# A language-model tower (attention, then a mixture of experts): last slots by one-hot products, one block, down product four tiles behind up

**Trace summary.** The page is one execution under the profiler, slowest core; times in us unless marked ns, Lnnn a source line. Parts: engine busy times, 40 slices in busy tenths (PEclk is TensorE's granted clock), DMA queues, the critical chain, the costliest instruction groups (busy, mean ns, idle before and its releaser), DMA issues. The chain is left out here.

```text
span 918.0 us, 16662 instructions
## 1 busy us (share of the span) xinstructions
PE 761.0 (83%) x5175; PEld 294.6 (32%) x5225; DVE 522.5 (57%) x1613; ACT 546.1 (59%) x510; POOL 360.5 (39%) x309
## 2 busy tenths in 40 slices
PE   3499996988899899989988994058999999999991
PEld 2132221222222222222222221024555555555551
DVE  6734573557776657675656467733555555555540
ACT  0368995899999999999999993112222222222220
POOL 7660030321431133133311344334666666675752
PEclk9589996899999999999999997579999999999996
DMA  1030103012101110111011114146889889898872
GB/s 38 1 90 2 35 12 35 13 36 70 46 13 36 47 47 13 59 47 47 14 35 47 48 34 120 44 90 122 155 152 154 159 156 160 154 160 152 157 122 38
DMA packets 144722, 67.98 MB, mean 74 GB/s; under 512 B 118182, under 2 KB 140344, under 8 KB 144654
## 3 DMA queue, kind: packets, MB, share of 16 engines
q1 hardware_dynamic: 128494, 49.60, 23.8%
q0 software_dynamic: 16160, 17.55, 12.8%
HBM read 22.52 MB, written 17.57 MB: 44 GB/s over the span
## 5 line engine op out<-in xcount | busy, mean ns | idle before, releaser
L701 ACT ACTIVATE shared<-PS 128x1536 f32<-128x1536 f32 x342 | 467.9, 1476 | 57.2 <-PE PS L335 47.7
L347 PE MATMUL PS<-shared,va 128*32 128x512 f32 x2048 | 279.8, 619 | 3.4 <-DVE room L1141 3.1
L586 POOL DMA_INDIRECT slots<-pair_no,room x64 | 63.3, 990 | 385.4 <-DVE room L827 370.8
L1368 PE MATMUL PS<-w_p,room 128*128 x782 | 188.9, 385 | 14.7 <-DMA room<-room 13.0
L335 PE MATMUL PS<-room,ak 32*128 32x512 bf16 x1024 | 132.3, 393 | 50.9 <-ACT shared L701 43.1
L1404 ACT ACTIVATE shared<-PS 128x512 f32<-128x512 f32 x68 | 40.6, 597 | 164.8 <-PE PS L1368 164.8
L1432 DVE SCALAR_TENSOR_TENSOR shared<-shared,room,PS 128x512 f32<-128x512 f32 x68 | 50.8, 748 | 137.0 <-ACT shared L1404 137.0
L1335 POOL DMA_INDIRECT out<-room,idx_tok x68 | 112.5, 1654 | 34.4 <-issue 19.0
L1377 PE MATMUL PS<-shared,room 128*128 x816 | 102.8, 276 | 20.6 <-issue 13.4
L1368 PEld LDWEIGHTS PS<-w_p,room 128*128 128x128 f16 x816 | 80.9, 99 | 98.0 <-issue 18.2
L1319 POOL DMA_INDIRECT room<-xrows,idx_tok x68 | 71.8, 1055 | 101.2 <-PE PS L1368 76.5
(11 more groups left out here) (257 smaller groups left out, 602.6 us busy)
## 6 DMA issues: line engine op xcount, KB each, us to landing
room<-w SPq DMA_DIRECT2D x24, 512.0 KB, 4.6
xrows<-room SPq DMA_DIRECT2D x16, 258.0 KB, 3.0
out<-room SPq DMA_DIRECT2D x16, 256.0 KB
room<-room SPq DMA_TRANSPOSE x204, 3.5
room<-xrows,idx_tok POOLq DMA_INDIRECT x68, 3.2
out<-room,idx_tok POOLq DMA_INDIRECT x68
slots<-pair_no,room POOLq DMA_INDIRECT x64, 6.4
xT<-xT SPq DMA_DIRECT2D x3, 256.0 KB, 5.8
```

The costliest lines, as they stand in the source:

```text
L347: last = pe.matmul(PS[32 * slot:32 * slot + 32, ACC, :], g.va[:, KT * (grp // HG) + kt, c, :], prob[:, (4 * quad + slot) % (RING * WIDE), ...
L586: pool.indirect_dma_start(g.slots, bass.IndirectOffsetOnAxis(pos_i[:, grp % 2, 2 * k + kk:2 * k + kk + 1].bitcast(U32), 0), g.pair_no[:, t ...
L701: act.activation(prob[:, at:at + n, :].rearrange("p n q -> p (n q)"), PS[:, buf:buf + n, :].rearrange("p c q -> p (c q)"), ACT.Exp).then_i ...
L1368: last = pe.matmul(PS[:, up_bank(k) + half, :], xsT[:, k, 2 * a + c, :], g.w13_p[:, w, c, ds(e, 1), FF * half:FF * half + FF].rearrange("p ...
```

**Starting point.**

| | before |
|---|---|
| time, median of 3 | 930.94 us |
| the profiled execution | 920.17 us, span 918.0 us |
| TensorE matmul busy | 761.0 us (83%) |
| VectorE busy | 522.5 us (57%) |
| ScalarE busy | 546.1 us (59%) |
| GpSimd busy | 360.5 us (39%) |
| TensorE busy and clock, 560 to 580 us | 4.11 of 20 us, clock 0.55 |
| TensorE busy and clock, 580 to 600 us | 0.67 of 20 us, clock 0.50 |
| TensorE busy and clock, 700 to 800 us | 95.24 of 100 us, clock 1.00 |
| DMA share, 700 to 800 us | 0.88 |

**Computes.**

```python
h = softmax(coeff_weight[x]) @ (base + lang_bias) * sqrt(256) + lang_bias[2] * 0.1    # x: (4, 1024), D 256
p = heads(layernorm(h) @ Wv.T + bv)                       # q = k = v = p, 16 heads of 16
h = h + (softmax(p @ p.T / sqrt(16)) @ p) @ Wo.T + bo
n = layernorm(h)
topk_logits, topk_idx = top_k(n @ moe_router, 2)          # 8 experts
w = softmax(topk_logits)
# per expert, over the tokens that chose it:
gate, up = split(n_sorted @ moe_w13[e], 2)                # 256 -> 2 x 512
out_dispatch = (silu(gate) * up) @ moe_w2[e]              # 512 -> 256
h = h.at[token_ids_sort].add(out_dispatch * w_sort[:, None])
```

**Change tried.** The last group of tokens no longer goes through the table in DRAM: VectorE writes one-hot rows of its slots (row and tile), and TensorE adds their products to the turned table. The table is read as soon as the tiles are counted. The two blocks become one, so that each engine goes on to the experts when its own conditions hold. ScalarE does part of the normalising of the last group, ranks and places of the group before it move ahead, and two pieces of weights are split later. In the experts, down runs four tiles behind up, the two halves of the hidden rows are turned in one DMA transpose, and the last tile's hidden rows are turned in TensorE. Twelve matmuls of 512 columns, whose result nobody reads, are put ahead of the first up product.

```diff
+        def last_residuals():
+            for kk in range(2):
+                t = tile_of(LAST, kk)
+                pe.matmul(PS[:, kk, 0:DE], g.xT[0:XROWS, P * t:P * t + P], g.resid[:], start=True, stop=False)
+
+        def last_rows():
+            pe.wait_ge(z_placed, LAST + 1)
+            for kk in range(2):
+                t = tile_of(LAST, kk)
+                pe.matmul(PS[:, kk, 0:DE], z_blk[:, LAST % 2, kk, :], g.pair[:, t % KT, :], start=False, stop=True).then_inc(h_mm, 1)
+
+        def slot_table():
+            pe.wait_ge(hot_ready, 1)
+            for k in range(4):
+                pe.matmul(PS[:, 0, 0:ECOLS], row_hot[:, k, :], tile_hot[:, k, :], start=k == 0, stop=False)
+            pe.wait_ge(table_copied, 1)
+            pe.matmul(PS[:, 0, 0:ECOLS], table_f[:], g.ident[:, 0:ECOLS], start=False, stop=True).then_inc(table_turned, 1)
...
-                if at in (5, 7):
-                    tile_rows(grp - 1, int(at == 7))
+                if at in (5, 6 if grp == LAST else 7):
+                    tile_rows(grp - 1, int(at > 5))
...
-            if at == 14 and grp >= 1:
+            if at == (10 if grp == LAST else 14) and grp >= 1:
...
-        fold(GROUPS - 1)
-        turn(GROUPS - 1)
-        tile_rows(GROUPS - 1, 0)
-        tile_rows(GROUPS - 1, 1)
-        rank(GROUPS - 1)
+        last_residuals()
+        fold(LAST)
+        turn(LAST)
+        last_rows()
+        rank(LAST)
+        slot_table()
         pe.wait_ge(near_ready, 1)
-        pe.matmul(PS[0:1, 1, 0:1], near_p[:], g.ones[:, 0:1], start=True, stop=True).then_inc(near_mm, 1)
-        pe.wait_ge(table_copied, 1)
-        pe.transpose(PS[:, 0, 0:P], table_f[:], g.ident[:]).then_inc(table_turned, 1)
+        pe.matmul(PS[0:1, 5, 0:1], near_p[:], g.ones[:, 0:1], start=True, stop=True).then_inc(near_mm, 1)
+        for n in range(12):
+            pe.matmul(PS[:, 0, :], g.ones_b[:], g.ak[:, 0:512], start=True, stop=True)
...
-        note(GROUPS - 1)
-        for n in range(BESIDE + WB, len(pieces)):
-            low(n)
         pool.wait_ge(row_ready, 1)
         for k in range(2):
-            pool.wait_ge(noted[k], 64 * (GROUPS // 2))
+            pool.wait_ge(noted[k], 64 * ((GROUPS - k) // 2))
         pool.indirect_dma_start(table_s[:], None, g.table,
                                 bass.IndirectOffsetOnAxis(row[:].bitcast(U32), 0),
                                 bounds_check=TROWS - 1, oob_is_err=True).then_inc(table_in, 16)
+        pool.wait_ge(idx_ready, 1)
+        for k in range(2):
+            pool.wait_ge(h_stored[k], 16 * (GROUPS // 2))
+            pool.wait_ge(x_stored[k], 16 * (GROUPS // 2))
+
+    def lows_left(pool):
+        for n in range(BESIDE + WB, len(pieces)):
+            pool.wait_ge(w_hi, n + 1)
+            pool.tensor_tensor(pieces[n][2], raw(n), pieces[n][1], ALU.subtract).then_inc(w_lo, 1)
...
-        for n in range(BESIDE, len(pieces)):
+        for n in range(BESIDE, BESIDE + WB):
             high(n)
-        gap_exp(GROUPS - 1)
+        act.wait_ge(scaled, 1)
+        for kk in range(2):
+            last = act.activation(xn[:, kk, :], h1s[:, LAST % 2, kk, 0:D], ACT.Identity, bias=mean[:, kk:kk + 1], scale=rstd[:, kk:kk + 1])
+        last.then_inc(halved, 1)
+        act.wait_ge(halved, 1)
+        act.copy(rows_h[:, LAST % 2, :, 0:D], xn[:]).then_inc(halved, 1)
+        gap_exp(LAST)
+        act.activation(g.warm[0:1, 0:1], g.ident[0:1, 0:1], ACT.Silu)
+        for n in range(BESIDE + WB, len(pieces)):
+            high(n)
...
+        def last_rows():
+            dve.wait_ge(halved, 2)
+            dve.tensor_tensor(rows_h[:, LAST % 2, :, D:2 * D], xn[:], rows_h[:, LAST % 2, :, 0:D], ALU.subtract)
+
+        def last_slots():
+            link(dve.tensor_scalar(at_row_i[:], pos_i[:, LAST % 2, :], P - 1, None, ALU.bitwise_and))
+            dve.tensor_copy(at_row[:], at_row_i[:])
+            firsts = prod[:].rearrange("p k (t e) -> p (k t) e", e=E)
+            link(dve.tensor_tensor(firsts, picked[:], first[3][:].unsqueeze(1).to_broadcast([P, 4, E]), ALU.mult))
+            link(dve.reduce_sum(at_tile[:], firsts, X))
+            link(dve.tensor_tensor(at_tile[:], at_tile[:], apart_f[:], ALU.add))
+            for k in range(4):
+                dve.tensor_scalar(row_hot[:, k, :], g.iota_r[:], at_row[:, k:k + 1], None, ALU.is_equal)
+                hot = dve.tensor_scalar(tile_hot[:, k, :], g.iota_r[:, 0:ECOLS], at_tile[:, k:k + 1],
+                                        late_no[:, k // 2, k % 2:k % 2 + 1], ALU.is_equal, ALU.mult)
+            hot.then_inc(hot_ready, 1)
+
+        def rows_cleared():
+            t = tile_of(LAST, 0)
+            dve.tensor_scalar(late_no[:], g.pair_no[:, t:t + 2, :].rearrange("p t k -> p k t"), float(-4 * T), None, ALU.add)
+            dve.memset(first_rows, 0.0).then_inc(zeroed, 1)
...
-        def flags_out():
+        def experts_of_tiles():
             link(dve.tensor_tensor(te_f[:], g.iota_r[0:1, 0:ECOLS].unsqueeze(1).to_broadcast([1, E - 1, ECOLS]),
                                    first[3][0:1, 1:E].unsqueeze(2).to_broadcast([1, E - 1, ECOLS]), ALU.is_ge))
             link(dve.tensor_reduce(te_sum[:, 1:ECOLS + 1], te_f[:].rearrange("p e t -> p t e"), X, ALU.add))
-            dve.tensor_copy(g.tile_expert[:, 1:ECOLS + 1], te_sum[:, 1:ECOLS + 1])
             dve.tensor_copy(g.tile_expert[:, 0:1], te_sum[:, 1:2])
+            dve.tensor_copy(g.tile_expert[:, 1:ECOLS + 1], te_sum[:, 1:ECOLS + 1]).then_inc(flags_ready, 1)
+
+        def flags_out():
             dve.wait_ge(near_mm, 1)
             link(dve.tensor_scalar(flags[:, 0:1], first[2][0:1, E - 1:E], float(USUAL), None, ALU.is_gt))
-            link(dve.tensor_tensor(flags[:, 1:2], flags[:, 0:1], PS[0:1, 1, 0:1], ALU.add))
-            dve.tensor_scalar(g.more[:], flags[:, 1:2], 1.0, None, ALU.min)
+            link(dve.tensor_tensor(flags[:, 1:2], flags[:, 0:1], PS[0:1, 5, 0:1], ALU.add))
+            dve.tensor_scalar(g.more[:], flags[:, 1:2], 1.0, None, ALU.min).then_inc(flags_ready, 1)
+
+        def slots_out():
+            dve.wait_ge(table_turned, 1)
+            link(dve.tensor_tensor(slot_i[:], PS[:, 0, 0:ECOLS], g.spare_row[:], ALU.min))
+            dve.tensor_scalar(g.idx_tok[:], slot_i[:], 1, None, ALU.logical_shift_right).then_inc(idx_ready, 1)
+            link(dve.tensor_scalar(second_i[:], slot_i[:], 1, None, ALU.bitwise_and))
+            dve.tensor_copy(g.second[:], second_i[:])
...
-            if grp == GROUPS - 1:
+            if grp == LAST:
+                rank_read_out(grp - 1)
+                places_out(grp - 1)
                 normalise(grp - 1)
-                normal_rows(grp - 1)
...
-        last = GROUPS - 1
-        places_out(last - 1)
-        fold_out(last)
-        place_blocks(last)
-        copy_rows(last, 0)
-        copy_rows(last, 1)
-        choose(last)
-        weigh(last - 1)
-        rank_read_out(last)
-        places_out(last)
+        normal_rows(LAST - 1)
+        fold_out(LAST)
+        place_blocks(LAST)
+        copy_rows(LAST, 0)
+        copy_rows(LAST, 1)
+        choose(LAST)
+        weigh(LAST - 1)
+        rank_read_out(LAST)
         tiles_out()
-        normalise(last)
-        normal_rows(last)
-        weigh(last)
+        normalise(LAST)
+        places_out(LAST)
+        last_rows()
+        weigh(LAST)
+        last_slots()
+        dve.wait_ge(table_in, 16)
+        dve.tensor_copy(table_f[:], table_s[:]).then_inc(table_copied, 1)
+        experts_of_tiles()
+        slots_out()
         near_out()
         flags_out()
-        dve.wait_ge(table_in, 16)
-        dve.tensor_copy(table_f[:], table_s[:]).then_inc(table_copied, 1)
-        dve.wait_ge(table_turned, 1)
-        link(dve.tensor_tensor(slot_i[:], PS[:, 0, 0:ECOLS], g.spare_row[:], ALU.min))
-        dve.tensor_scalar(g.idx_tok[:], slot_i[:], 1, None, ALU.logical_shift_right)
-        link(dve.tensor_scalar(second_i[:], slot_i[:], 1, None, ALU.bitwise_and))
-        link(dve.tensor_copy(g.second[:], second_i[:]))
-
-    return sync, gpsimd, vector, scalar, tensor
+
+    return sync, gpsimd, lows_left, vector, scalar, tensor
...
         def turn_hidden(k, j):
-            sp.wait_ge(split_step, j + 1)
-            sp.sem_inc(sp_step, 1)
-            sp.dma_start_transpose(hidT[:, k, 0:4], halves[:, k, 0]).then_inc(hT_in[k], 16)
             sp.wait_ge(hid_split, j + 1)
             sp.sem_inc(sp_step, 1)
-            sp.dma_start_transpose(hidT[:, k, 4:8], halves[:, k, 1]).then_inc(hT_in[k], 16)
+            sp.dma_start_transpose(hidT[:, k], halves[:, k].rearrange("p a f -> p (a f)")).then_inc(hT_in[k], 16)
 
         def body(i, last):
             for k in range(XBUF):
-                turn_hidden(k, i * XBUF + k)
                 if not last:
+                    turn_hidden(k, i * XBUF + k)
                     turn_x(k, i + 1)
+                elif k < XBUF - 1:
+                    turn_hidden(k, i * XBUF + k)
...
+        lows_left(pool)
...
```

(127 more changed lines are left out.)

4 lines of the change are left out of this document (2 added, 2 removed).

**After the run.** Change in run time: -3.2%.

The kernel after took 898.2 us (median of four runs, 894.8 to 899.8) against 928.7 us for the kernel before (median of four runs, 925.6 to 952.6): a ratio of 0.968, 95% interval 0.963 to 0.973. The run of 952.6 us was in a slower state and is left out of the ratio; without it the median before is 926.4 us. That is 28 to 30 us less. The profiled execution took 899.81 us, its span is 897.9 us against 918.0.

The account below looks back on a forecast made before the run. The prediction took three places on the path that sets the end: the handover from attention to experts (17 us), the steady tiles (9) and the end (4). Their sum, 30 us, makes 931 into 901 us, between 887 and 914.

Parts of the forecast that it names:

- its first part: Between attention and experts: down 0 starts near 603 us in place of 618.10, with four ups done; together 17 us.
- 15 and 2.7 us: Between attention and experts: down 0 comes 15 us earlier, and one up product ahead is worth 2.7 us.
- The notes of the last group: Before the first gather: one-hot products take the four notes off the path, so the table's read starts some 12 us earlier.
- VectorE's chain: Between attention and experts: after the change VectorE's own chain sets the first gather, put at about 586 us.
- The block's end: Between attention and experts: the block's end comes before the first gather and goes with the change; no size of its own.
- The twelve matmuls: Ahead of the first up: about 5 us in the time of gather and transpose, costing little; ups run at full clock.
- one tile more of slack and one transpose fewer: Steady part of the experts: hidden rows come back hardly before down wants them; the cure wins 9 us.
- 3.99 us: Steady part of the experts: time of a tile where nothing is late, against a mean of 4.24 us.
- its 16 us: Steady part, down 0 to down 65: the loss from late tiles, of which part should be won back.
- The DMA share of 0.88: Steady part of the experts: the DMA share may keep the rest of the 16 us from being won back.
- The end: Last tile: down 67 waits 4.26 us for its transpose and runs at half clock; turning in TensorE saves about 4 us.

**Why the time came out where the prediction put it, and which steps of it were off.**

**The main cause.** The kernel became 28 to 30 us faster (898.2 us against 928.7, or 926.4 without the slowest run) because three stretches became shorter. From the last sums of attention, copied by VectorE, to the first down product of the experts ("down 0") it was 61.1 us and is 48.1: 13.0 us less, with one up product more done in it (2.6 us). A tile of the experts takes 4.08 us in place of 4.25, which is 10.5 us from down 0 to down 63. And the end became 3.9 us shorter. These add up to 30.0 us. The forecast was 17, 9 and 4 us, and 901 us in all. (The terms of its first part, 15 and 2.7 us, make 17.7; they were put down as 17.) So each stretch was right to some 2 us, though the shares inside the first two were not as the prediction had them. That the sum comes so near is in part luck, as attention itself ended later than before and was not in the sum (below). Against 922.3 us for the kernel before in another round, two variants of the kernel after whose handover was 2.2 and 2.5 us longer took 895.7 and 895.9 us, 26 to 27 us less.

**The notes of the last group: the step that missed.** The prediction held that the four notes of the last group, the wait for them and the table's read came before the first gather, and that one-hot products would let the read start some 12 us earlier. The read did: it came 17.3 us after the last sums in place of 29.1. What missed is what that would be worth. With the last group noted in DRAM again the table was read 10.3 us later, but the gather came 2.2 us and down 0 2.5 us later. VectorE's own chain (choosing, ranking, counting, normalising) runs beside the notes, and in the kernel before it ended last, as its timeline shows:

```profile
591.57 0.14 DVE L864 TENSOR_SCALAR more<-room 1x1 int32<-1x1 f32 x1
...
591.64 0.20 DVE L1159 CAST room<-room 128x128 f32<-128x128 int32 x1
...
592.69 0.20 DVE L1162 TENSOR_SCALAR idx_tok<-room 128x74 int32<-128x74 int32 x1
```

VectorE went straight from its flags (L864) to the copy of the table (L1159), without a wait. The wait of GpSimd for a DMA was real, and had little on the path behind it. The prediction named VectorE's chain as what sets the gather after the change; it already set it before.

**The block's end: named, and given no price.** With attention and experts in two blocks again, all else as after, the first gather came at 38.5 us in place of 30.5 and down 0 at 57.8 in place of 48.1. Without the twelve matmuls as well it was 38.4 and 57.9. So one block is worth 8.0 us at the gather and 9.7 at down 0, the largest single part of the handover. It is more than the engines' meeting: no engine may go on to the experts until VectorE has finished work that the first gather doesn't need (2.8 us of flags), and from there 6.2 us pass. Part of this is the order of the kernel after, which puts the flags behind the list of tokens; in the kernel before the gather came 5.6 us behind the list, in the kernel after 0.95 us, which is 4.6 of the 11.0 us that the gather gained. The other 6.4 us are VectorE's: its list is ready at 29.5 us in place of 35.9.

**VectorE's chain.** In the kernel before, an operation on 128x4 elements took 3.39 us and one on 128x2 elements 4.85 us while GpSimd split pieces of weights, and each ended when GpSimd's did (570.2 and 582.0 us); the same two take 0.17 and 0.16 us in the kernel after. With the last two pieces split in the gap in the kernel after, an operation of 0.19 us took 2.06, and down 0 came 2.7 us later. The Trainium skill says, in "SBUF — State Buffer", section "SBUF: two separate sides", that GpSimd and some VectorE operations (those in a two-port mode, or with two inputs in SBUF) share one pair of ports, locked for the whole instruction by whichever starts first. The traces agree, with operations that stand until GpSimd's ends, though the one of 4.85 us started 0.6 us ahead of GpSimd's and stood through two of them. The change lost some of this again. It moved the normalised rows of the group before last ahead of the last group's fold, where GpSimd splits the other pieces; timeline of the kernel after:

```profile
567.98 4.52 POOL L611 TENSOR_TENSOR shared<-room,shared 128x1024 bf16<-128x1024 f32 x2 [2.36 <-ACT shared L712]
...
568.29 2.23 DVE L850 CAST room<-room 128x512 f16<-128x512 f32 x1
...
570.56 2.49 DVE L851 TENSOR_TENSOR room<-room 128x512 f16<-128x512 f32 x1
...
572.97 0.34 DVE L781 RECIPROCAL room<-PS 128x32 f32<-128x32 f32 x1
```

These two operations took 1.1 us together in the kernel before. The fold was ready at 568.8 us and read at 572.97. The 3.6 us that they stood are more than the 2.1 us by which down 0 came behind the forecast (48.1 us for 46); that the one made the other was read from the trace and not tried.

The parts that were undone don't simply add up. The block and the twelve matmuls together give 9.8 us at down 0, the one-hot products 2.5 and the weights 2.7: 15.0 us, against 15.6 for the whole change (13.0, and 2.6 for the up product more). What the new order on VectorE and ScalarE's part of the normalising give was not tried alone.

**The twelve matmuls.** The forecast was that they cost little and let the ups run at full clock. Without them the first up came at the same time (36.9 us) and down 0 at 50.3 in place of 48.1, so they give 2.2 us. With two blocks they gave next to nothing (57.8 against 57.9 us), since TensorE was idle for 7.9 us behind them and the first up ran at half clock again. The Trainium skill ("TensorE: Matmul & The Clock Gate", section "Part 1: The HAM clock gate") has the clock at 1.2 GHz when idle and 2.4 GHz when busy; the traces agree, with a matmul of 512 columns every 0.43 us in these twelve, and ups of 0.22 us behind them.

**The steady part: the size right, the reason half right.** The forecast put 9 us on one tile more of slack and one transpose fewer, and the stretch from down 0 to down 63 gained 10.5. How the two share it was not said. With down three tiles behind up and one transpose for the hidden rows a tile took 4.237 us; with four tiles and two transposes 4.189; with both changes 4.078; with neither (before) 4.248. So the single transpose alone gives nothing, and the slack alone about a third. There are two limits of nearly the same length. The first is SyncE's queue: three transposes keep it busy for 4.12 us of each tile, and with slack but two transposes for the hidden rows the chain of waits ran through it for 63%. The second is the way of the hidden rows from up to down: at three tiles behind TensorE waits ahead of down, mostly 0.2 to 0.7 us.

Some 4 of the 10.5 us are of another kind. The kernel before has one wait ahead of down of 2.3 us, with 3.4 us at half clock behind it, and two tiles there took 12.0 us in place of 8.2. Each of the two variants with only one of the changes has exactly one such place, and none of the six traces with both changes has one. What makes the wait is open. Outside it a tile took 4.18 us before, 4.19 with the single transpose alone, 4.11 with the slack alone, and 4.07 with both.

The forecast took 3.99 us as what a tile takes where nothing is late. That was a little high: a third of the tiles of the kernel before took under 3.95 us, so there was more to win back than its 16 us. The DMA share of 0.88, from which it expected trouble, rose to 0.99, and the tile still became shorter.

**The end.** Forecast 4 us by turning the last hidden rows in TensorE. From down 63 to the end it is 6.5 us less, 2.6 of them the up product already done, which leaves 3.9. The last down starts 0.4 us after TensorE is free, in place of 4.3, and at full clock.

**What was not in the sum.** Attention ended at 566.9 us in the trace after and at 557.0 in the one before. Two things make this up. At 20 to 25 us VectorE has gaps of 0.5 to 1.3 us between small operations that follow each other at 0.2 us before, and the first query product comes at 37.7 us in place of 33.8. All eight traces of the kernel after and its variants have such gaps (query product at 36.5 to 37.8 us), and the one trace before has none. The variants with two blocks have them too. Why is open: the code there is the same. And the clock stayed at its lower level for 27.3 us in the second such stretch of attention (20.5 before); it was 10.2 us in three variants, whose attention ended at 556 to 558 us.

**What to carry to other kernels.**

Ask of a wait on a DMA what else has to be done by then: the wait that ends last on the consumer's own engine sets the time, and a table read 10 us earlier was worth 2 us. An end of a block costs more than its meeting point, since all work, of every engine, has to be done before the next stage's first step; here it was 8 us. Where a loop has two limits of nearly the same length (a queue's issue time and a latency), try both cures together: here one alone gave nothing and the other a third. A queue that never waits can be a limit even where the chain of waits runs through another engine. And look at single tiles as well as at their mean: one wait of 2.3 us, and the half clock behind it, made 4 us of the difference.

**What the runs showed of the hardware.**

- A DMA transpose from SBUF to SBUF held SyncE's queue nearly the same at both widths: 1.23 us with 1,024 columns, 1.19 us with 512. Three a tile, with 0.1 to 0.2 us between them, made 4.12 us.
- The DMA share of all 16 engines can stand at 0.99 over 100 us while TensorE is 97% busy beside it.
- Twelve matmuls, nearly all at half clock, ahead of a stage brought 2.2 us when the stage followed at once, and nothing with 7.9 us idle behind them.
- A small VectorE operation can stand for 2 to 5 us while GpSimd works on pieces of 128x1024: 0.16 to 0.19 us became 2.06, 3.39 and 4.85 us.
- The same instruction streams of attention ended between 556.2 and 566.9 us in eight traces, as the second stretch at half clock took 10.2 to 27.3 us and the first query product came at 36.5 to 37.8 us. A difference of 2 us can't be read from a whole time here, while stretches counted from the last sums repeat within 0.2 us (36.7 to 36.9 us to the first up product in four traces).
